# Graph network kernel: destination one-hots of an edge block by one tensor comparison with numbers in PSUM, and the last adjacency counts of a loop first in their step

## The diff under test

In `hot`, 17 VectorE comparisons of 125 columns, each with its own scalar, become one tensor comparison of 17 x 125 elements whose second operand is broadcast along the columns. That operand, the 17 relative destination numbers of each partition, moves from SBUF to PSUM, into columns of bank 0 beside `shares`; for block 1 a wait guards that bank. In the last step that treats counts (block 24 in layer one, 23 in layer two) the cutting into fields on VectorE, and the conversion and mask on ScalarE, go to the start of the step; `scalar_fields` is split so that the copies of the turned columns (`scalar_cols`) keep their place. In layer two's last TensorE step the turning of the count columns goes ahead of `add_up`.

```diff
@@ class Adjacency
-        self.k, self.odd, self.id16 = k, odd, id16
+        self.k, self.odd, self.id16, self.last = k, odd, id16, T - 1 - odd
@@ def scalar_fields
         e.activation(self.mask[:, :], self.A[:, 0:N], ACT.Relu, bias=self.huge[:, 0:1],
                      scale=-HUGE).then_inc(*self.neg_made.by())
+
+    def scalar_cols(self, e, t):
+        k, m = self.k, t // 2
         if m > 0:
             e.wait_ge(*self.adj_out.at(32 * m))
         for g in range(7):
@@ def by_edges
-        rel = k.sb(ctx, [128, W, 1])
@@
         shares = k.PS[:, 0, 0:4 * W].rearrange("p (w h) -> p w h", h=4)
+        rel = k.PS[:, 0, 4 * W:5 * W]
@@ def hot(b)
                     e.wait_ge(*eg_in[b % 6].at(16 * (b // 6 + 1)))
-                    e.tensor_scalar(rel[:, :, :], egs[b % 6][:, :, 0:1], float(b * P), None,
-                                    ALU.subtract).then_inc(*vs.by())
+                    if b == 1:
+                        e.wait_ge(*widened.at(1))
+                    e.tensor_scalar(rel, egs[b % 6][:, :, 0], float(b * P), None, ALU.subtract).then_inc(*vs.by())
                     if b >= 2:
                         e.wait_ge(*dt_turned.at(5 * (b - 1)))
                         e.wait_ge(*widened.at(b - 1))
                     if adj.has(b - 2):
                         adj.wait_used(e, b - 2)
                     e.wait_ge(*vs.now())
-                    for w in range(W):
-                        m = e.tensor_scalar(dts[b % 2][:, w, :], ioP[:, :], rel[:, w, :], None, ALU.is_equal)
-                    m.then_inc(*dt_made.by())
+                    e.tensor_tensor(dts[b % 2][:, :, :], ioP[:, :].unsqueeze(1).broadcast_to([128, W, P]),
+                                    rel.unsqueeze(2).broadcast_to([128, W, P]), ALU.is_equal).then_inc(*dt_made.by())
@@ VectorE loop
                 for i in range(T + 4):
+                    if i - 3 == adj.last:
+                        adj.vector_fields(e, i - 3)
                     if 0 <= i - 2 < T:
                         maxima(i - 2)
@@
-                    if adj.has(i - 3):
+                    if adj.has(i - 3) and i - 3 < adj.last:
                         adj.vector_fields(e, i - 3)
@@ ScalarE loop
                 for i in range(T + 4):
+                    if i - 3 == adj.last:
+                        adj.scalar_fields(e, i - 3)
@@
                     if adj.has(i - 3):
-                        adj.scalar_fields(e, i - 3)
+                        if i - 3 < adj.last:
+                            adj.scalar_fields(e, i - 3)
+                        adj.scalar_cols(e, i - 3)
@@ TensorE, def step
                     if turning:
                         turn(u + 1, times)
+                    elif cols and not second:
+                        adj.tensor_cols(e, times)
@@
                     add_up(u, times)
-                    if cols and not second:
+                    if cols and not second and turning:
                         adj.tensor_cols(e, times)
```

## The program it belongs to

```python
h = (x @ W.T).reshape(N, H, C)                 # H = 4 heads, C = 64
a_s = jnp.einsum('nhc,hc->nh', h, att_src)
a_d = jnp.einsum('nhc,hc->nh', h, att_dst)
e = jax.nn.leaky_relu(a_s[src] + a_d[dst], NEG_SLOPE)
m = jax.ops.segment_max(e, dst, num_segments=N)
p = jnp.exp(e - m[dst])
denom = jax.ops.segment_sum(p, dst, num_segments=N)
alpha = p / (denom[dst] + 1e-16)
out = jax.ops.segment_sum(alpha[:, :, None] * h[src], dst, num_segments=N)
# layer one (self loops among the edges): x = x + elu(out + bias) + x
# layer two (no self loops): relu(out), then a third attention layer
```

## Baseline

| what | value |
|---|---|
| time, median of 3 runs | 4482.26 us (4481.51 to 4483.03) |
| the profiled execution's own time | 4479.03 us |
| its span | 4477.3 us |
| TensorE matmul busy | 3570.5 us (80%) |
| VectorE (DVE) busy | 2767.1 us (62%) |
| ScalarE (ACT) busy | 1648.2 us (37%) |
| GpSimd (POOL) busy | 1263.6 us (28%) |
| edge loop of layer one, 80 to 640 us | DVE busy 478.18 of 560 us, POOL 422.01, PE 412.38 |
| edge loop of layer two, 1040 to 1640 us | DVE busy 469.22 of 600 us, POOL 420.13, PE 432.74 |

### Its profile

The page is one execution under the profiler, slowest core; times in us unless marked ns, Lnnn a source line. Parts: engine busy times, 40 slices in busy tenths (PEclk is TensorE's granted clock), DMA queues, the critical chain, the costliest instruction groups (busy, mean ns, idle before and its releaser), DMA issues. The chain is left out here.

```text
span 4477.3 us, 68167 instructions
## 1 busy us (share of the span) xinstructions
PE 3570.5 (80%) x23854; PEld 3133.4 (70%) x23854; DVE 2767.1 (62%) x7730; ACT 1648.2 (37%) x4318; POOL 1263.6 (28%) x1266
## 2 busy tenths in 40 slices
PE   4777774645787776997999999799999599959696
PEld 3556653543666665784888888689999599949596
DVE  6899895563888848873777777742234533353444
ACT  1344442112344444562666666621111123220132
POOL 6777751545777710000000000000000122200164
PEclk8787786877888888999999999999998799979798
DMA  5455533244555554500000000053444311154324
GB/s 157 132 157 143 157 109 105 77 118 108 145 152 149 157 146 119 142 6 15 1 1 1 1 1 1 12 127 107 124 117 145 120 38 37 35 127 112 131 72 131
DMA packets 196559, 418.28 MB, mean 93 GB/s; under 512 B 54821, under 2 KB 127659, under 8 KB 195840
## 3 DMA queue, kind: packets, MB, share of 16 engines
q1 hardware_dynamic: 135296, 250.07, 19.7%
q0 software_dynamic: 60928, 164.04, 13.1%
HBM read 329.61 MB, written 84.35 MB: 92 GB/s over the span
## 5 line engine op out<-in xcount | busy, mean ns | idle before, releaser
L810 POOL DMA_INDIRECT sb<-features,sb x850 | 839.8, 988 | 262.2 <-issue 256.9
L1925 PE MATMUL ps<-sb 128*128 128x125 f32 x5400 | 688.4, 283 | 73.9 <-DVE sb L1984 73.2
L1925 PEld LDWEIGHTS ps<-sb 128*128 128x128 f32 x5400 | 636.5, 191 | 125.8 <-DVE sb L1984 115.2
L2211 PE MATMUL ps<-sb 125*125 125x256 f16 x5000 | 571.6, 275 | 15.8 <-DVE sb L2311 15.8
L2211 PEld LDWEIGHTS ps<-sb 125*125 125x125 f16 x5000 | 559.2, 138 | 21.0 <-issue 16.1
L136 POOL IOTA sb<- 128x56 f32 (+9 forms) x30 | 5.5, 218 | 1699.6 <-POOLq L1642 1608.8
L1951 ACT ACTIVATE sb<-ps 128x125 f32<-128x125 f32 x1350 | 359.8, 276 | 255.5 <-PE ps L1925 255.5
L2916 ACT ACTIVATE sb<-ps,sb 128x128 f32<-128x128 f32 x784 | 220.4, 376 | 546.7 <-PE ps L2844 546.7
L1100 PE MATMUL ps<-sb 128*125 128x260 f32 x1700 | 384.8, 385 | 15.5 <-PEq L1098 15.0
L1100 PEld LDWEIGHTS ps<-sb 128*125 128x125 f32 x1700 | 317.9, 188 | 96.7 <-issue 45.1
L2844 PE MATMUL ps<-sb 128*128 128x128 f32 x3136 | 381.5, 277 | 2.2 <-DVE sb L2885 2.2
(11 more groups left out here) (321 smaller groups left out, 5307.2 us busy)
## 6 DMA issues: line engine op xcount, KB each, us to landing
sb<-adj SPq DMA_DIRECT2D x125, 683.6 KB
neg<-sb SPq DMA_DIRECT2D x25, 683.6 KB
adj<-sb SPq DMA_DIRECT2D x25, 683.6 KB
sb<-neg SPq DMA_DIRECT2D x25, 683.6 KB
sb<-rows_y SPq DMA_DIRECT2D x30, 560.0 KB
sb<-in_L_ffn_W SPq DMA_DIRECT2D x16, 1024.0 KB, 12.6
sb<-features,sb POOLq DMA_INDIRECT x850
sb<-adj SPq DMA_DIRECT2D x125, 79.3 KB
```

Source lines behind the costliest of these rows:

```text
L810: e.indirect_dma_start(hgs[i % 4][:, w, :], None, k.HR, indirect(ids[i % 3][:, w:w + 1])).then_inc(*hg_in[i % 4].by(16))
L1925: return e.matmul(k.PS[:, b, 0:NC], V[:, y, row, :], self.old_h(n)[:, y, :], start=False, stop=y == 1, skip_group_check=True)
L2211: m = e.matmul(self.k.PS[0:P, v % 2, 0:D], self.ads[v % self.RING][:, j * P:j * P + P], part[:, j, :], start=j == 0 and x == 0, stop=j == ...
```

## Timing with the edit

The edit saved 0.56% of the run time.

The kernel with the change takes 4458.02 us (4455.92 to 4458.86), the kernel before, run beside it, 4482.65 us (4481.51 to 4488.06): the ratio is 0.9944, 95% interval 0.9932 to 0.9956, so the change makes it faster by 0.56%, 24.6 us. The two profiled executions differ by 21.1 us of span (4477.3 to 4456.2).

A forecast was written before the change was run, and what follows sets the result against it. VectorE's program was taken to bound layer one and GpSimd's gathers layer two. Terms of 12 + 7 + 5 = 24 us, with perhaps 1 us from gathers, made 25 us, to 4457 us, 8 times in 10 between 4445 and 4470.

The forecast's parts named there:

- Who sets the pace: Edge loops: VectorE's own program limits layer one, at 22.4 us a block; gathers on GpSimd limit layer two, 53.0 us waited.
- The comparison's length: Each block on VectorE: 2125 elements in about 2.35 us against 2.87 us, saving 12 us in layer one.
- No new stall of the gathers: GpSimd beside the long comparison: gathers keep 0.95 us, so no new stall of GpSimd is expected.
- The way to the other side: Both layers: long comparison holds GpSimd about 1 us a step, giving about 4495 us; chance of slower 0.05.
- The end of layer one: After layer one's loop: fields cut before `add_up` ends leave only closing and column copies behind it, about 7 us earlier.
- The end of layer two: Fields, `add_up` and turning stood in a row; fields first delays last sums some 3 us, layer ends about 5 us earlier.
- The extra microsecond from the gathers: Gathers that the old comparisons brushed: perhaps 1 us more gain.

## Afterwards

### Why the prediction was right, and where it missed

The main cause of the gain is two unrelated things of nearly equal size. In layer one VectorE's program, not the gathers, set the pace of the edge loop, and the one comparison is 0.5 us a block shorter than the 17: the new comparison alone, with the counts in their old order, made the kernel 13.5 us faster, and in its trace layer one's loop is 12.2 us shorter. And at each layer's end work stood in a row that the new order breaks up: the new order alone, with the 17 comparisons, made it 13.3 us faster, 7.6 us at the end of layer one and 4.1 us at that of layer two.

**Who sets the pace: right.** The prediction took VectorE as the limit in layer one because its copy of gathered data never waited for a gather, and GpSimd in layer two because it waited there 25 times. A further comparison of 0.85 us a block, put into layer one, lengthened that loop by 20.7 us (24 x 0.85 = 20.4); put into layer two it left the time at 4457.29 us, against 4458.02 us without it. GpSimd is about equally busy in both loops (422.01 and 420.13 us before), so its busy time could not have told this.

**The comparison's length: right.** It was put at 2.35 us from an operation with one operand in SBUF and one in PSUM, 1.1 ns an element; it takes 2.37 us, against 2.87 us for the 17. So 0.5 us a block, and 12 us predicted for the loop of layer one, 12.2 us measured with the comparison alone and 11.5 us in the whole change.

**No new stall of the gathers: right, and it was the step that mattered most.** The way to the other side was a long comparison that holds the gathers up, priced at about 1 us a block and 4495 us. With the numbers in PSUM the gathers issued beside it take 0.95 us. With the numbers left in SBUF, and nothing else altered, a gather that began beside the comparison took up to about 3.0 us, 1.8 and 2.0 us more a block in the two layers, and the kernel 4530.1 us, 72 us more than the change: the hold is real, at nearly twice the price put on it. Putting the numbers in PSUM is therefore the condition of this gain. The Trainium skill (SBUF — State Buffer, section "Who interferes with whom") says that a VectorE instruction with at most one SBUF input, outside its two-port modes, does not contend with GpSimd. The trace of the change agrees: 0.95 us. The same section of the Trainium skill says that one with two SBUF inputs contends with a GpSimd instruction that reads SBUF. The trace with the numbers in SBUF agrees: 3.00 us. That section of the Trainium skill also infers that such a two-input operation does not hold up the making of DMA descriptors, which needs the write interface. An indirect gather, which takes its indices from SBUF, was held here all the same; which part of it waited, the trace does not show.

**The end of layer one: right.** About 7 us were predicted, 7.6 us measured. The last fields no longer wait for the sums and the closing work but are cut (at 679.41 us) while TensorE still adds up (until 684.22 us).

**The end of layer two: right in size, with one reading wrong.** About 5 us were predicted; 5.3 us came in the whole change and 4.1 us with the order alone. The prediction saw fields, `add_up` and turning in a row. In the trace before, the fields were cut from 1619.76 to 1622.64 us, beside `add_up` (1616.88 to 1626.52 us); what stood in a row was `add_up`, the turning from 1626.36 us, the copies and the write. So what broke the row here is that the turning goes ahead of `add_up`, for which the fields have to be early; no run moves one without the other. As forecast, the last sums come later: `add_up` ended 25.4 us after the start of the previous block's product before, 28.0 us after it now. Only part of that is the fields: of the 2.8 us that VectorE spends on them first, about 2 us lie beside TensorE's sums of the block before, so that the last product starts only 0.8 us later (13.8 to 14.6 us after the one before it); another 1.8 us lie between the start of that product and `add_up` (1.9 us before, 3.7 us after), where most of the turning of the columns now stands, which waits for ScalarE's copies. The layer pays 2.6 us there and still gains, since the write of the counts, which used to end it, now starts at 1602.54 us, 9.1 us before `add_up` ends.

**The extra microsecond from the gathers: wrong.** The prediction added 1 us for gathers in layer two that the old comparisons brushed. The gathers there took 548.13 us before, 549.04 us with the new comparison alone and 550.36 us in the whole change: no gain, but 1 to 2 us more in these single executions. What the old comparisons added to gathers, summed over the timeline of layer two, was about 0.8 us, and the new one adds about 0.2 us; so the term itself was about right. But a short operation with two SBUF operands in the closing of a block (0.42 us) was running when 18 gathers began instead of 2, and made them 4.3 us longer instead of 0.5 us; net of all, the stretch grew by 2.2 us. The step counted one term and took the others as fixed. Over all kernels of the study whose comparison had its numbers in PSUM this stretch came out between 547.6 and 550.4 us, so it moves by more than the term; that the meetings of operations and gathers cause all of this is not shown.

**The total: near in part by luck.** 25 us were predicted and 24.6 us measured between the medians. The two traces differ by 21.1 us only: there the three right terms give 24.4 us, the wrong one takes 2.2 us off where it was to add 1 us, and the rest of the span takes 1 us more. The executions of the kernel before spread by 6.6 us, so the last microseconds of the agreement say nothing.

### What to carry to other kernels

Ask in each stage separately which engine waits for which: two loops of the same code had different limits, and a wait that is absent 25 times says more than a busy share. When many short VectorE operations become one long one beside GpSimd's indirect DMAs, keep one of its operands in PSUM (72 us here), and check the gathers beside it rather than the operation's own time. At the end of a pipelined loop, look at what ends last and move work that has no reason to wait ahead of it, even if it delays something else a little.

### What the runs showed of the hardware

The size of the hold is worth knowing: one VectorE operation of 2.38 us with both operands in SBUF kept a gather that began 0.19 us after it for 3.00 us instead of 0.95 us. Of the 425 gathers of a layer 25 were held in this way, one a block, and each ended 0.81 to 0.83 us after the operation, whenever in it the gather began; this cost 43.8 and 49.5 us in the two layers. VectorE itself took the same time with the second operand in PSUM (2.37 us) as in SBUF (2.38 us).
